# A graph layer with experts: four of eight slot maps moved into the first expert, three weight splits given to VectorE, gathers and scatters issued later

**Profiler page.** One profiled execution on the slowest core, in us unless ns is written; L12 is line 12 of the kernel. 1 busy time (PEld: TensorE's weight loads), 2 busy tenths in 40 slices (PEclk: granted clock), 3 DMA queues, 4 the chain that ended last, 5 costly groups with the idle time before them and its releaser, 6 DMA issues.

```text
span 780.3 us, 13946 instructions
## 1 busy us (share of the span) xinstructions
PE 673.4 (86%) x4497; PEld 606.5 (78%) x4497; DVE 608.2 (78%) x1112; ACT 338.4 (43%) x718; POOL 255.8 (33%) x201
## 2 busy tenths in 40 slices
PE   2899999999999999981245899898989899998983
PEld 2888888888886777761034899898989899998983
DVE  3699999999975556557857497959797989989861
ACT  2511111111124433324000577768686868686841
POOL 4300000000000000002023276757677787767551
PEclk9699999999999999996555799999999999999996
DMA  8700000000000111116005076776867676767511
GB/s 236 210 1 1 0 0 0 0 0 0 0 3 5 49 52 45 36 51 242 0 11 171 14 230 220 230 231 201 269 196 246 180 264 199 230 218 226 178 19 20
DMA packets 43933, 87.37 MB, mean 112 GB/s; under 512 B 2509, under 2 KB 2672, under 8 KB 43907
## 3 DMA queue, kind: packets, MB, share of 16 engines
q1 hardware_dynamic: 40367, 80.80, 32.2%
q0 software_dynamic: 3072, 6.13, 3.6%
q10 hardware_dynamic: 468, 0.10, 0.1%
HBM read 78.85 MB, written 8.18 MB: 112 GB/s over the span
## 4 chain that ended last, share of the span: by engine, by line
PE 65%; DVE 19%; issue 8%; ACT 2%; DVEq 2%; DMA 1%; POOL 1%; SPq 0%; ACTq 0%; POOLq 0%
PE bank L773 18%; PE bank L774 12%; PE bank L543 9%; PE bank L567 6%; PE bank L649 5%; DVE pre L1432 3%; DVE parts L1394 3%; PE bank L591 2%; PE bank L582 2%; DVE hid L1407 2%; PE bank L519 2%; PE bank L732 2%; DMA raw_qk<-in_L_mix_W_qkv_dram 1%; PE bank L767 1%; DVE X L1258 1%
## 5 line engine op out<-in xcount | busy, mean ns | idle before, releaser
L773 PE MATMUL bank<-xgT,parts 128*128 128x376 f32 x512 | 152.5, 341 | 16.9 <-DVE pre L1432 15.5
L976 ACT ACTIVATE parts<-raw 128x512 fp32r<-128x512 f32 x256 | 142.4, 619 | 39.0 <-PE bank L774 35.0
L773 PE MATMUL bank<-hid,parts 128*128 128x376 f32 x512 | 151.2, 338 | 0.3 <-DVE pre L1432 0.3
L774 PE MATMUL bank<-hid,parts 128*128 128x256 f32 x512 | 144.5, 282 | 0.0
L774 PE MATMUL bank<-xgT,parts 128*128 128x256 f32 x512 | 144.2, 282 | 0.0
L1394 DVE TENSOR_TENSOR parts<-raw,parts 128x512 fp32r<-128x512 f32 x128 | 128.2, 1028 | 11.8 <-ACT parts L976 11.8
L458 POOL TENSOR_TENSOR parts<-raw,parts 128x512 fp32r<-128x512 f32 x64 | 95.8, 1498 | 111.7 <-ACT parts L976 111.1
L773 PEld LDWEIGHTS bank<-xgT,parts 128*128 128x128 f32 x512 | 97.4, 190 | 19.3 <-DVE pre L1432 17.5
L423 POOL MEMSET lower_e<- 125x64 f32 x1 | 0.2, 156 | 325.5 <-DVE stats L1268 325.5
L543 PEld LDWEIGHTS bank<-key1h,src_w 128*128 128x128 bf16 x972 | 91.8, 98 | 18.5 <-issue 15.2
L543 PE MATMUL bank<-key1h,src_w 128*128 128x220 bf16 x972 | 103.1, 257 | 3.3 <-DVE A L1115 3.3
(11 more groups left out here) (245 smaller groups left out, 912.0 us busy)
## 6 DMA issues: line engine op xcount, KB each, us to landing
raw<-in_L_ffn_w_dram SPq DMA_DIRECT2D x64, 1024.0 KB, 5.1
out_dram<-X SPq DMA_DIRECT2D x10, 250.0 KB
xn_rows<-xn_t SPq DMA_DIRECT2D x10, 250.0 KB
X<-in_x_dram SPq DMA_DIRECT2D x1, 2240.0 KB
raw_qk<-in_L_mix_W_qkv_dram SPq DMA_DIRECT2D x1, 2048.0 KB, 9.3
raw_g<-in_L_gnn_W_dram SPq DMA_DIRECT2D x1, 1024.0 KB, 18.0
Wv<-in_L_mix_W_qkv_dram SPq DMA_DIRECT2D x1, 1024.0 KB, 20.8
Wo<-in_L_mix_W_out_dram SPq DMA_DIRECT2D x1, 1024.0 KB, 21.1
```

Of the source, the lines that this page charges most:

```text
L773: mm(ps[:, 0:2 * SLOTS], parts[:, slot, 0, row, cols], moving, start=start, stop=False, skip_group_check=True)
L774: return mm(ps[:, 0:WIDE], parts[:, slot, 1, row, cols], moving[:, 0:WIDE], start=False, stop=stop, skip_group_check=True)
L976: av(parts[:, c % WR, 0, j, :], raw[:, c % WR, j, :], ACT.Copy).then_inc(w_hi_ready, 1)
```

**Old kernel.**

- time, median of 3: 784.65 us (781.87 to 786.11)
- profiled execution: 782.0 us, span 780.3 us, mean granted TensorE clock 0.927
- TensorE (PE) busy: 673.4 us, 86%
- VectorE (DVE) busy: 608.2 us, 78%
- ScalarE (ACT) busy: 338.4 us, 43%
- GpSimd (POOL) busy: 255.8 us, 33%
- split, ScalarE, L976: 256 times, mean 619 ns
- split, VectorE, L1394: 128 times, mean 1028 ns
- split, GpSimd, L458 and L460: 64 times each, mean 1498 and 1614 ns

**Computes.**

```python
probs = softmax(xf @ gate_w.T + gate_b)
topw, topi = top_k(probs, 2)
wm = where(routed, w_te, -1.0)
sel_w, sel_idx = top_k(wm.T, cap)            # cap = 187 tokens of each of 8 experts
xg = xf[sel_idx]
h = gelu(einsum('ecd,edh->ech', xg, w1) + b1, approximate=False)   # 512 -> 2048
out = einsum('ech,ehd->ecd', h, w2) + b2                           # 2048 -> 512
of = zeros.at[sel_idx].add(out * sel_w)
```

**Patch.** Four maps (`EARLY`) are made before the first expert, the other four in its pieces 1 to 6. In the early stage VectorE makes all four rows of the low parts of pieces 0 to 2, and GpSimd none. In every expert the gather for the next one moves from piece 1 to piece 4, the accumulating DMA from piece 2 to piece 5, the release of `y` from piece 6 to piece 7, and each piece's `split_end` goes ahead of them. TensorE waits for all tokens and weights ahead of its first `turn_in(1)`.

```diff
+    EARLY, LATE = LEAD + 1, 2
 # GpSimd
             gather(0)
-            for k in range(LEAD):
-                split_end(k)
             pool.wait_ge(x2_stored, 16 * T)
             for e in range(NE):
                 for c in range(NP):
-                    if c == 1 and e < NE - 1:
+                    if e * NP + c + LEAD < NE * NP:
+                        split_end(e * NP + c + LEAD)
+                    if c == NCH and e < NE - 1:
                         pool.wait_ge(xgT_out, e * 2 + 2)
                         gather(e + 1)
-                    if c == 2 and e > 0:
+                    if c == NCH + 1 and e > 0:
                         add_rows(e - 1)
-                    if c == 6 and e > 0:
+                    if c == NP - 1 and e > 0:
                         pool.wait_ge(y_stored, 32 * e)
                         pool.sem_inc(y_free, 1)
-                    if e * NP + c + LEAD < NE * NP:
-                        split_end(e * NP + c + LEAD)
 # TensorE
-            for e in range(NE):
-                slots(e)
+            for e in range(EARLY):
+                slot_rows(e, bank[4])
+                slot_join(e, bank[6])
...
                     if c == NP - 1 and not last_one:
                         pe.wait_ge(y_ready, e * 2 + 2)
+                        if first:
+                            pe.wait_ge(token_ready, NE)
+                            pe.wait_ge(slot_w_ready, NE)
                         turn_in(e + 1)
...
+                        if first and j == 1 and LATE < c <= LATE + NE - EARLY:
+                            slot_join(c - 1 - LATE + EARLY, PX[1])
...
+                    if first and LATE <= c < LATE + NE - EARLY:
+                        slot_rows(c - LATE + EARLY, PX[0])
 # ScalarE, at the end of a piece
+                    if first and LATE < c <= LATE + NE - EARLY:
+                        slot_weights(c - 1 - LATE + EARLY, PX[1])
+                    if first and LATE <= c < LATE + NE - EARLY:
+                        slot_copy(c - LATE + EARLY, PX[0])
 # VectorE, at the end of a piece
+                    if first and LATE < c <= LATE + NE - EARLY:
+                        tokens(c - 1 - LATE + EARLY, PX[1])
+                    if first and LATE - 1 <= c < LATE - 1 + NE - EARLY:
+                        slot_hot(c + 1 - LATE + EARLY)
...
+            def first_lo(c, rows):
+                for j in rows:
+                    dve.wait_ge(w_hi_ready, c * CH + (j + 1))
+                    low = v.tensor_tensor(parts[:, c, 1, j, :], raw[:, c, j, :], parts[:, c, 0, j, :].bitcast(F32), ALU.subtract)
+                    if j == CH - 3:
+                        low.then_inc(w_lo_ready, 1)
+                    if j == CH - 1:
+                        low.then_inc(w_end_ready, 1)
+
             slot_hot(0)
-            tokens(0)
-            for e in range(1, NE):
-                if e % 2 == 1 and e // 2 < LEAD:
-                    for j in range(CH):
-                        split_lo(0, e // 2, j)
-                slot_hot(e)
-                if e > 1:
-                    tokens(e - 1)
-            tokens(NE - 1)
-            dve.wait_ge(slot_w_ready, NE)
+            slot_hot(1)
+            first_lo(0, range(CH - 1))
+            tokens(0, bank[6])
+            first_lo(0, (CH - 1,))
+            slot_hot(2)
+            tokens(1, bank[6])
+            first_lo(1, range(CH))
+            slot_hot(3)
+            tokens(2, bank[6])
+            first_lo(2, range(CH))
+            tokens(3, bank[6])
             x_lo(0)
             expert(0, True, False)
```

More of the change, by code:

```diff
@@ L724, in _, with slot_rows, slot_join @@
             ranks(bank[3], sel)
-            def slots(e):
+            def slot_rows(e, to):
                 pe.wait_ge(slot1h_ready, e + 1)
-                if e >= 2:
-                    pe.wait_ge(map_ready, e - 1)
                 for t in range(T):
-                    last = mm(bank[4 + e % 2][0:VALS, 0:ROWS], vals[:, t, e, :], slot1h[:, e % 2, t, :], start=(t == 0), stop=(t == T - 1))
+                    last = mm(to[0:VALS, 0:ROWS], vals[:, t, e, :], slot1h[:, e % 2, t, :], start=(t == 0), stop=(t == T - 1))
                 last.then_inc(map_out, 1)
+            def slot_join(e, joined):
                 pe.wait_ge(map_ready, e + 1)
-                if e >= 2:
-                    pe.wait_ge(token_ready, e - 1)
-                    pe.wait_ge(slot_w_ready, e - 1)
+                if e >= 1:
+                    pe.wait_ge(token_ready, e)
+                    pe.wait_ge(slot_w_ready, e)
                 for c in range(2):
-                    last = mm(bank[6 + e % 2][0:SB, 2 * c:2 * c + 2], slot_map[:, e % 2, c * SB:(c + 1) * SB], join[:], start=True, stop=True)
+                    last = mm(joined[0:SB, 2 * c:2 * c + 2], slot_map[:, e % 2, c * SB:(c + 1) * SB], join[:], start=True, stop=True)
                 last.then_inc(join_out, 1)
@@ L992, in take_y, with slot_copy, slot_weights @@
                 av(y[:, 0, :], PX[0][0:SB, :], ACT.Copy, scale=slot_w[:, ds(e, 1), 0]).then_inc(y_ready, 1)
+            def slot_copy(e, mapped):
+                act.wait_ge(map_out, e + 1)
+                av(slot_map[:, e % 2, :], mapped[0:VALS, 0:ROWS], ACT.Copy).then_inc(map_ready, 1)
+            def slot_weights(e, joined):
+                act.wait_ge(token_ready, e + 1)
+                av(slot_w[:, e, :], joined[0:SB, 0:4].rearrange("p (c v) -> p c v", v=2)[:, :, 1], ACT.Copy).then_inc(slot_w_ready, 1)
             def expert(e, first, last_one):
@@ L1022, in _ @@
                     split_hi(0, c, j)
[L1023 to L1030, removed]
+            for e in range(EARLY):
+                slot_copy(e, bank[4])
+                slot_weights(e, bank[6])
             x_hi(0)
@@ L1381, in slot_hot, with tokens @@
                                 ALU.is_equal).then_inc(slot1h_ready, 1)
-            def tokens(e):
+            def tokens(e, joined):
                 dve.wait_ge(join_out, e + 1)
-                v.tensor_copy(token[:, e, :], bank[6 + e % 2][0:SB, 0:4].rearrange("p (c v) -> p c v", v=2)[:, :, 0]).then_inc(token_ready, 1)
+                v.tensor_copy(token[:, e, :], joined[0:SB, 0:4].rearrange("p (c v) -> p c v", v=2)[:, :, 0]).then_inc(token_ready, 1)
             PH, PX, PO = (bank[0], bank[1], bank[4]), (bank[2], bank[3]), (*bank[5:8], bank[4])
```

**After the run.** The kernel now needs 2.3% less time.

The kernel takes 765.88 us (median of 4 runs, 765.37 to 766.34) against 783.88 us before (781.87 to 786.11): ratio 0.9765, 95% interval 0.9742 to 0.9788, 18.0 us faster. The profiled execution took 766.34 us, its span is 764.6 us, 15.7 us shorter than that of before (780.3).

What follows compares the result with a forecast made beforehand. The prediction took the map round trips to bound the early stretch, then the first tokens' gather; VectorE was full in the first expert. Sum: 784.65 - 19 saved + 6.5 paid back there = 772 us, range 766 to 778.

Steps and rivals of the forecast that it cites:

- changes nothing much: Moved gathers and accumulating DMAs: they keep one piece of slack before their readers, so no gain or loss was counted.
- The slack that the prediction gave the moved gathers: In the experts: moved gathers and accumulating DMAs were to leave one piece, some 5 us, before their readers.
- The stretch ahead of the first expert: From first one-hot compare to first expert product, 37.1 us before: first product near 417.5, 19 us saved.
- map round trips: Ahead of the first expert: four of eight VectorE, TensorE and ScalarE trips go, 2.9 us each, 11.6 us together.
- the stall of VectorE in the middle: Amid the early maps, 8.78 us in two weight splits: removed, some 7.5 us, as GpSimd no longer splits there.
- the new floor: First tokens' gather: second half issued at 408.54 for 0.99 us, lands 4 to 6.5 us later; input turn near 414.
- VectorE's added splits: Ahead of the first expert: six more splits of 0.6 us on VectorE, said to fit beside the round trips.
- The first expert paid 8.4 us, not 6.5: First expert: about 6.5 us lost, from compares some 3.5, later maps on TensorE 2.6 and token copies some 0.4.
- 2.6 for two: TensorE in the first expert: later maps cost about half of 1.76 + 0.80 us each at full clock, 2.6 for two.

**Why the prediction was wrong.**

Forecast was a faster kernel at 772 us, some 12.5 us saved; measured were 765.88, 18.0 saved. The direction held, the sum was short by 6 us, and three of its terms were off. That it came so near is in part luck: a gain that was left out, 10.7 us in the later experts by the two traces, stood against 4.1 and 1.9 us by which two other terms were too favourable.

**The main cause of the gain was forecast as nothing.** The prediction said that moving the gathers and the accumulating DMAs to the second layer "changes nothing much", because it asked only whether their readers would still get them in time. With GpSimd's moves alone, the maps untouched, the kernel before went from 785.75 to 774.12 us: 11.6 us, the larger part of the gain. Two steps of VectorE matter here: the `hid` subtraction makes the low part of the first layer's output, and the `pre` sum reads a first-layer product and so frees its bank for TensorE. Before, GpSimd issued the accumulating DMA in the first layer and ran its two splits straight behind it. The `hid` subtraction, which started during that issue, took 3.98 us instead of about 1.4, the next `pre` sum came late, and TensorE waited 2.2 us in each later expert. TensorE's waits for `pre` fell from 15.8 to 3.1 us in all with the whole change, and to 1.7 us with the moves alone. With the accumulating DMAs alone put back in the first layer, ahead of the piece's splits, the 4 us subtraction returned and the whole kernel took 787.65 us, no less than before the change (785.75); part of that is a second stall, of VectorE's splits behind the gather, that this mixture brought. The row of these waits, and the mean `hid` time of 1375 ns (1124 after), stood in the profile before; the prediction did not ask what made them.

In the Trainium skill, "SBUF — State Buffer", section "Who interferes with whom", a VectorE instruction with two SBUF inputs contends with a GpSimd instruction that reads SBUF, and issue order decides who blocks. The traces agree for a `hid` subtraction of 1.39 us in the kernel after: it started 0.31 us into a split of GpSimd and ended 0.41 us behind it. They do not agree for the one of 3.98 us in the kernel before: by its record it started 0.51 us ahead of the first split, and it waited for both, which the order of these starts alone does not explain.

The slack that the prediction gave the moved gathers, one piece of some 5 us, was not there either: TensorE waited 0.6 to 0.8 us for their rows in six of the seven later experts, 4.5 us in all. Whether moving the accumulating DMAs but leaving the gathers early would save this was not run.

**The stretch ahead of the first expert shrank by 14.9 us, not 19.** This is the stretch from VectorE's first compare for the maps to the first expert product. Four of its eight map round trips and the stall of VectorE in the middle (8.78 us for two splits) did go: the four early maps were done 13.9 us after the first compare. The prediction named the first gather as the new floor but gave its second half the old issue time of 0.99 us, and said that VectorE's added splits fit beside the round trips. They fit on VectorE, but eight of them ran while GpSimd issued this second half, which then took 6.71 us, and TensorE waited 5.5 us for the rows. With these splits put behind the fourth map the issue took 1.82 us, TensorE did not wait for the rows, and the first product came 19.1 us after the first compare (22.2 in the kernel after). The trace of the kernel before held a sign of it: there the first half of the same gather took 3.44 us beside two compares of VectorE.

**The first expert paid 8.4 us, not 6.5.** The two traces show two costs. On VectorE three of the four later compares took 2.2 us there instead of 1.15, each beside a split of GpSimd, and a piece of the first layer grew from about 5.3 to 6.9 us (the spacing of the `hid` subtractions) in the two pieces with a compare that have a piece of this layer behind them. On TensorE each map took 0.99 + 0.49 us, 5.9 us for four where the prediction charged 2.6 for two, and the waits for `pre` grew from 0.3 to 1.8 us. No run here separates the two costs, which overlap in part.

So the maps together were worth 14.9 - 8.4 = 6.5 us in the traces, and 5.2 us when measured without GpSimd's moves, against 12.5 forecast; the larger part of the gain came from what was forecast as neutral.

**What to carry to other kernels.**

When an engine's work moves, ask not only whether its readers still get it in time, but which instructions of other engines now run beside it: here a VectorE subtraction that started beside GpSimd's DMA issue stood for 3.98 us, until both splits behind that issue were through. A mean time well above an instruction's shortest (1375 against 529 ns for `hid`) on the path of the bottleneck is worth a look at the longest single case before any sum. It is worth trying such a DMA where the engine that could be held up has slack; in the second layer here it left TensorE waits for `pre` of 0.2 us in each later expert, not 2.2.

**What the runs showed of the hardware that was not expected.**

VectorE's two-input subtractions and GpSimd's splits usually took turns (1.2 to 1.7 us each, where a `hid` subtraction took 0.53 at its shortest). But where it started during the issue of an indirect DMA and splits followed at once, VectorE got nothing until GpSimd paused: 3.98 us behind two splits, and 8.78 us for two subtractions behind six splits in the stretch ahead of the first expert of the kernel before. In the other direction, a gather instruction took 6.71 us beside eight VectorE splits, 1.82 us with these splits moved away, and 0.99 us in the kernel before. But in the first expert of the kernel after another took only 1.43 us beside two VectorE splits, so what decides its length is not settled here.

A stall of TensorE of 2.2 us once cost more than itself. In the kernel before, the busy times of three stretches (us; PE, PEld, DVE, ACT, POOL, granted clock, DMA share, GB/s) show it in expert 1:

```profile
495.00:500.00 5.00, 2.77 (x15) 2.52 (x14) 5.00 (x7) 2.33 (x6) 1.94 (x2) 0.85 0.73 159
500.00:505.00 5.00, 5.00 (x30) 5.00 (x29) 4.97 (x6) 4.19 (x9) 4.06 (x3) 0.81 0.54 176
...
500.00:501.00 1.00, 1.00 (x5) 1.00 (x4) 1.00 (x3) 1.00 (x3) 0.54 (x1) 0.50 1.05 410
```

TensorE stood still until 497.87 us. In steps of 1 us the granted clock was 1.00 up to 498, 0.75 in the next, then twice 0.50, the lower of its two levels (1.2 GHz), 0.55 from 501 to 502, and 1.00 again. The two stretches of 5 us hold 15 and 30 products where 36 to 39 is usual, and that expert took 42.7 us where the others with the same stall and a clock of 1.00 took 41.1. The other six stalls of this trace had a clock of 1.00 behind them. With the stalls in place the single runs with the maps but without GpSimd's moves lay between 773.37 and 782.34 us, and those of the kernel after, without them, between 765.37 and 766.34; that the clock makes this spread is likely but not shown. Why it fell behind one of the stalls only is left open.
